# A state-space prologue with angles as odd half steps times turns, and all decays on ScalarE

**Profiler page.** One profiled execution on the slowest core, in us unless ns is written; L12 is line 12 of the kernel. 1 busy time (PEld: TensorE's weight loads), 2 busy tenths in 40 slices (PEclk: granted clock), 3 DMA queues, 4 the chain that ended last, 5 costly groups with the idle time before them and its releaser, 6 DMA issues. The chain is left out here.

```text
span 219.6 us, 4148 instructions; the slowest of 8 cores (217.6 to 219.6 us)
## 1 busy us (share of the span) xinstructions
PE 186.1 (85%) x1457; PEld 156.9 (71%) x1457; DVE 141.3 (64%) x442; ACT 140.6 (64%) x349; POOL 148.2 (67%) x124
## 2 busy tenths in 40 slices
PE   0099630567999999999999999989989999999995
PEld 0033110557989888998898889979967788888894
DVE  4999899799659678015526677577577163881611
ACT  2299995799788763546578958958958906750000
POOL 2000079999999999995736997997997984651000
PEclk9999796585699999999999999999999999999999
DMA  5970041000039505460089970740584005000202
GB/s 127 310 248 1 0 145 46 0 3 0 3 113 279 184 1 191 128 258 1 3 245 292 310 301 4 215 170 1 187 229 168 3 0 191 0 3 0 78 21 96
DMA packets 4628, 25.02 MB, mean 114 GB/s; under 512 B 640, under 2 KB 1024, under 8 KB 2048
## 3 DMA queue, kind: packets, MB, share of 16 engines
q1 hardware_dynamic: 4608, 24.76, 34.4%
HBM read 23.71 MB, written 1.05 MB: 113 GB/s over the span
## 5 line engine op out<-in xcount | busy, mean ns | idle before, releaser
L181 POOL TENSOR_TENSOR w_low<-w_raw,w_high 128x512 fp32r<-128x512 f32 x72 | 97.5, 1393 | 16.2 <-ACT w_high L166 16.2
L372 POOL TENSOR_TENSOR s_w<-s_g,s_e 128x512 f32<-128x512 f32 x16 | 21.7, 1382 | 26.1 <-ACT s_e L606 26.1
L166 ACT CAST w_high<-w_raw 128x2048 fp32r<-128x2048 f32 x19 | 36.0, 1903 | 0.0
L961 PE MATMUL banks<-x_high,w_low 128*128 128x256 f32 x128 | 33.0, 294 | 0.0
L961 PE MATMUL banks<-x_high,w_high 128*128 128x256 f32 x128 | 31.5, 282 | 0.0
L1174 ACT ACTIVATE at_scores<-at_scores,at_minima 128x128 f32<-128x128 f32 x64 | 24.8, 390 | 6.3 <-DVE at_minima L1277 6.3
L724 PE MATMUL banks<-s_w,s_v 128*64 128x64 f32 x256 | 16.5, 303 | 12.9 <-DVE s_v L545 10.2
L724 PEld LDWEIGHTS banks<-s_w,s_v 128*64 128x64 f32 x256 | 15.5, 210 | 14.6 <-DVE s_v L545 11.2
L961 PEld LDWEIGHTS banks<-x_high,w_low 128*128 128x128 f32 x128 | 24.3, 190 | 1.4 <-issue 1.2
L961 PEld LDWEIGHTS banks<-x_high,w_high 128*128 128x128 f32 x128 | 24.4, 191 | 0.1
L694 PE MATMUL banks<-mean_w 128*128 128x512 f32 x16 | 10.1, 799 | 11.4 <-DVE s_r L427 11.4
(11 more groups left out here) (213 smaller groups left out, 430.4 us busy)
## 6 DMA issues: line engine op xcount, KB each, us to landing
w_raw<-weights SPq DMA_DIRECT2D x20, 1024.0 KB, 7.9
out<-ff_result SPq DMA_DIRECT2D x3, 256.0 KB, 2.1
ff_lora_a_gate<-la_gate SPq DMA_DIRECT2D x1, 544.0 KB, 7.6
at_out_b<-out_b SPq DMA_DIRECT2D x1, 512.0 KB, 3.7
ff_base_b<-base_b SPq DMA_DIRECT2D x1, 512.0 KB, 4.7
ff_lora_b<-lora_bt SPq DMA_DIRECT2D x1, 512.0 KB, 8.3
s_pack<-pack SPq DMA_DIRECT2D x1, 448.0 KB, 5.4
out<-ff_result SPq DMA_DIRECT2D x2, 128.0 KB, 1.7
```

What stands on the lines that cost most here:

```text
L166: nc.scalar.copy(M.high[k][:, :], M.raw[k][:, :]).then_inc(S.w_high, 1)
L181: ins = nc.gpsimd.tensor_tensor(out=M.low[k][:, piece], in0=M.raw[k][:, piece], in1=M.high[k][:, piece].bitcast(F32), op=ALU.subtract)
L372: ins = ptt(out=w[k % NW][:, :, :, :], in0=spread(G[:, :, chunk(k)].rearrange("p c s -> p s c"), 3, NA), in1=spread(E[:, :, chunk(k)].rear ...
L961: ins = nc.tensor.matmul(*operands, start=(m == 0), stop=(m == ALL3 - 1))
```

**Old kernel.**

| | us |
|---|---|
| time before, median of 3 runs | 221.28 (221.04 to 221.47) |
| span of the profiled execution, slowest of 8 cores | 219.6 (cores 217.6 to 219.6) |
| TensorE busy in the profiled execution | 186.1 (85%) |
| GpSimd busy | 148.2 (67%) |
| VectorE busy | 141.3 (64%) |
| ScalarE busy | 140.6 (64%) |

**Task.**

```python
dt = exp(log_dt)                                # (128,)
A = -exp(inv_A_real) + 1j * A_imag              # (128, 64)
dtA = A * dt[:, None]
Cc = B * x * (exp(dtA) - 1.0) / A               # x: 16 x 128 x 64, complex
V = exp(dtA[:, :, None] * arange(1024))
h = 2.0 * einsum('chn,hnl->chl', Cc, V).real    # 16 x 128 x 1024
h = h + attention(layernorm(h))
h = h + feed_forward(layernorm(h))
```

**Patch.**

- The angle of a near lag is an odd half step (0.5, 1.5, ..., made on GpSimd) times a per-position turn `uc`, in one VectorE product into PSUM, instead of a sum of coarse and fine turns that were wrapped ahead; the coarse factors' angles are the same steps times `uw`, on VectorE instead of ScalarE.
- ScalarE takes exp of inv_A_real, and of the sum of the logs (`rough`), and makes all 16 coarse and 64 near decays from `rough`; VectorE's series of exp runs for dt alone, and its far multiply of 16 decays is gone.
- The second half of E1 goes through PSUM, its sine and its product after the first near chunk; the formula for G is regrouped into wider operations.
- ScalarE casts weight units 0 and 1 within the chunk loop; before, VectorE cast unit 0. The last two chunks' odd rows are copied by ScalarE, not VectorE.
- w1 and w2 become one tensor W of two parts; GpSimd adds the two for all 8 chunks (`APART` is empty), as it did before (`POOL_SUMS` holds all 8).
- 5 warm-up matmuls instead of 8; the first half's average waits for all turns to be made instead of for V of 6 chunks; the second low part waits for all chunks.

```diff
 NM = NB // 2
-NJ = 8
-NI = NM // NJ
 NV, NW, NR = 4, 4, 2
-LEAD = 11
-FIRST_COPY, MULTIPLIED = 24, 16
-POOL_SUMS = tuple(range(NCH))
-SHARED = (NCH - 2, NCH - 1)
+NEAR, FIRST_COPY = 29, 37
+APART = ()
 NQ = 4
-WARM_UP = 8
+WARM_UP = 5
...
+        link(nc.gpsimd.iota(M.odd_i[:, :], pattern=[[1, NM]], base=0, channel_multiplier=0))
+        link(nc.gpsimd.tensor_scalar(M.odd[:, :], M.odd_i[:, :], 1.0, 0.5, ALU.mult, ALU.add))
+        odd_cosines = M.odd[0:NSTATE, :].rearrange("p (m e) -> p m e", e=2)[:, :, 1]
+        nc.gpsimd.tensor_scalar(odd_cosines, odd_cosines, -1.0, None, ALU.mult).then_inc(steps_made, 1)
...
+            w = W[k % NW]
+            for r, (G, E) in enumerate(((G1, E1), (G2, E2))):
+                ins = ptt(out=w[:, r, :, :, :], in0=spread(G[:, :, chunk(k)].rearrange("p c s -> p s c"), 3, NA),
                           in1=spread(E[:, :, chunk(k)].rearrange("p a s -> p s a"), 2, CB), op=ALU.mult)
-            if k in POOL_SUMS:
+            if k not in APART:
                 link(ins)
-                ins = ptt(out=w1[k % NW][:, :, :, :], in0=w1[k % NW][:, :, :, :], in1=w2[k % NW][:, :, :, :], op=ALU.add)
+                ins = ptt(out=w[:, 0, :, :, :], in0=w[:, 0, :, :, :], in1=w[:, 1, :, :, :], op=ALU.add)
...
+        mark(logs_summed, tt(logs[:, :], inv_a, log_dt, ALU.add))
         for n in range(EXP_STEPS):
-            for h in range(2):
-                if n:
-                    after(expo[h])
-                mark(expo[h], exp_step(n, em[h], em_i[h], inp[:, h, :], ex[:, h, :]))
-        minus_ar, dt = ex[:, 0, :], ex[:, 1, :]
-        after(expo[0])
-        after(expo[1])
-        mark(sig_ready, stt(sig[:, :], minus_ar, -1.0, dt, ALU.mult, ALU.mult))
+            if n:
+                after(expo)
+            mark(expo, exp_step(n, em, em_i, log_dt, dt[:, :]))
...
+        mark(angle, ts(u64[:, :], u[:, :], 2.0 * NM, M.phase[:, 0:1], ALU.mult, ALU.add))
+        mark(f_chain, tt(f3[:, :], br, aim, ALU.mult))
+        after(angle)
+        mark(angle, ts(t0[:, :], u64[:, :], 2.0 * ROUND, 2.0 * ROUND, ALU.add, ALU.subtract))
...
-        mark(fine_chain, tt(fine_at, spread(u[:, :], 1, NJ), spread(M.steps[:, :], 2, SEQ), ALU.mult))
-        for i in range(NI):
-            ins = ts(coarse[:, i, :], u[:, :], float(NJ * i), M.phase[:, 0:1], ALU.mult, ALU.add)
-        mark(coarse_chain, ins)
+        mark(uw_ready, tt(uw, u64[:, :], t0[:, :], ALU.subtract))
+        mark(uc_ready, ts(uc, u[:, :], M.phase[:, 0:1], None, ALU.add))
...
+        def turn_e(h, out):
+
+            after(uw_ready)
+            mark(e_turned, tt(out, spread(M.odd[:, 0:NA], 2, HS), spread(uw[:, h * HS:(h + 1) * HS], 1, NA), ALU.mult))
+
+        def frac(h, at):
+
+            mark(e_whole, ts(whole_e[h], at, ROUND, ROUND, ALU.add, ALU.subtract))
             after(e_whole)
-            mark(frac_e, tt(channels(E1, h), whole_e[h], channels(E1, h), ALU.subtract))
...
-            total = turns(k).rearrange("p (i j s) -> p i j s", j=NJ, s=SC)
-            mark(summed, tt(total, spread(coarse[:, :, chunk(k)], 2, NJ), spread(fine[:, :, chunk(k)], 1, NI), ALU.add))
-
-        def decay_far():
-
-            dve.wait_ge(decayed, 1)
-            tt(dec[:, NB - MULTIPLIED:, :], dec[:, 0:MULTIPLIED, :], spread(dec_far, 1, MULTIPLIED), ALU.mult).then_inc(multiplied, 1)
+            mark(summed, tt(by_lag(turns(k)), spread(M.odd[:, :], 2, SC), spread(uc[:, chunk(k)], 1, NM), ALU.mult))
...
+        dve.wait_ge(steps_made, 1)
+        turn_e(0, channels(E1, 0))
+        after(f_chain)
+        tt(F[:, 0, :], f1[:, :], f0[:, :], ALU.subtract)
+        mark(f_chain, tt(F[:, 1, :], f2[:, :], f3[:, :], ALU.add))
+        after(e_turned)
+        frac(0, channels(E1, 0))
+        dve.wait_ge(tanh_ready, 1)
+        mark(den_chain, ts(less[:, :], tnh[:, :], -1.0, 1.0, ALU.mult, ALU.add))
+        after(den_chain)
+        mark(den_chain, stt(den[:, :], q0[:, :], 0.25, less[:, :], ALU.mult, ALU.mult))
+        after(den_chain)
+        mark(den_chain, nc.vector.reciprocal(den[:, :], den[:, :]))
+        after(den_chain)
+        after(f_chain)
+        mark(f_chain, tt(F[:, :, :], F[:, :, :], spread(den[:, :], 1, 2), ALU.mult))
         dve.wait_ge(trig, 2)
-        after(grown_chain)
-        tt(numr[:, :], grown[:, :], ch[:, :], ALU.mult)
-        mark(k_chain, stt(numi[:, :], grown[:, :], 2.0, half[:, :], ALU.add, ALU.mult))
+        mark(k_chain, tt(numr[:, :], tnh[:, :], ch[:, :], ALU.mult))
...
-        whole_turns()
         for k in range(3):
             add_turns(k)
-        decay_far()
-        for k in range(3):
-            wrap(k)
-        dve.wait_ge(multiplied, 1)
+        dve.wait_ge(e2_ready, 1)
+        turn_e(1, turned_e)
+        after(e_turned)
+        frac(1, turned_e)
+        wrap(0)
+        wrap(1)
+        dve.wait_ge(decayed, 1)
         multiply(0)
-        for k in range(NCH - 2):
+        wrap(2)
+        decay_e(1)
+        for k in range(NCH - 1):
             if k + 3 < NCH:
                 add_turns(k + 3)
             multiply(k + 1)
             if k + 3 < NCH:
                 wrap(k + 3)
-        multiply(NCH - 1)
-        mean_off(0)
-        weight_high_dve(nc, dve, M, S, 0)
+            if k == NCH - 3:
+                mean_off(0)
         scale(0)
...
+        for k in APART:
+            add_second_part(k)
+        dve.wait_ge(filled, NCH)
...
-            for odd_s in range(1 if k in SHARED else 2):
+            for odd_s in range(2):
...
         act.wait_ge(cols, 1)
-        nc.scalar.activation(M.spare[:, :], M.phase[:, 0:1], ACT.Tanh)
-        act.wait_ge(sig_ready, 1)
-        nc.scalar.activation(tnh[:, :], sig[:, :], ACT.Tanh, scale=0.5).then_inc(tanh_ready, 1)
+        nc.scalar.activation(M.spare[:, :], M.phase[:, 0:1], ACT.Exp)
+        act.wait_ge(in_sem, 16)
+        nc.scalar.activation(ar[:, :], inv_a, ACT.Exp).then_inc(ar_ready, 1)
+        act.wait_ge(logs_summed, 1)
+        nc.scalar.activation(rough[:, :], logs[:, :], ACT.Exp).then_inc(rough_ready, 1)
+        act.wait_ge(rough_ready, 1)
         for a in range(NA):
-            ins = nc.scalar.activation(dec_e[:, a, :], sig[:, :], ACT.Exp, scale=float(NB * a))
+            ins = nc.scalar.activation(dec_e[:, a, :], rough[:, :], ACT.Exp, scale=-float(NB * a))
         ins.then_inc(decayed_e, 1)
-
-        act.wait_ge(u32_ready, 1)
-        for a in range(NA):
-            ins = nc.scalar.activation(E1[:, a, :], u32[:, :], ACT.Identity, bias=M.phase[:, 0:1], scale=float(2 * a + 1))
-        ins.then_inc(e_phased, 1)
-        for b in range(LEAD):
-            nc.scalar.activation(dec[:, b, :], sig[:, :], ACT.Exp, scale=float(b))
+        for b in range(NEAR):
+            if b == NEAR - 4:
+                act.wait_ge(sig_ready, 1)
+                nc.scalar.activation(tnh[:, :], sig[:, :], ACT.Tanh, scale=0.5).then_inc(tanh_ready, 1)
+            decay(b)
+        act.wait_ge(u_ready, 1)
         nc.scalar.activation(half[:, :], u[:, :], ACT.Sin, scale=TWO_PI / 2).then_inc(trig, 1)
         nc.scalar.activation(ch[:, :], u[:, :], ACT.Sin, scale=TWO_PI / 2, bias=M.magic[:, 1:2]).then_inc(trig, 1)
-        for h in range(2):
-            act.wait_ge(frac_e, h + 1)
-            nc.scalar.activation(channels(E1, h), channels(E1, h), ACT.Sin, scale=-TWO_PI).then_inc(sin_e, 1)
-        for b in range(LEAD, NB - MULTIPLIED):
-            nc.scalar.activation(dec[:, b, :], sig[:, :], ACT.Exp, scale=float(b))
+        act.wait_ge(frac_e, 1)
+        nc.scalar.activation(channels(E1, 0), channels(E1, 0), ACT.Sin, scale=-TWO_PI).then_inc(sin_e, 1)
+        for b in range(NEAR, NB):
+            ins = decay(b)
             if b == FIRST_COPY:
                 e_swapped(0)
-        nc.scalar.activation(dec_far, sig[:, :], ACT.Exp, scale=float(NB - MULTIPLIED)).then_inc(decayed, 1)
-        rounds(0)
+            if b == NB - 6:
+                rounds(0)
+        ins.then_inc(decayed, 1)
         rounds(1)
+        sines(0)
         rounds(2)
-        for k in range(3):
-            sines(k)
+        act.wait_ge(frac_e, 2)
+        nc.scalar.activation(turned_e, turned_e, ACT.Sin, scale=-TWO_PI).then_inc(sin_e, 1)
+        sines(1)
+        sines(2)
         for k in range(NCH - 3):
             rounds(k + 3)
             if k == 0:
                 e_swapped(1)
+                weight_high(nc, act, M, S, 0)
             else:
                 leave(k - 1)
+            if k == 2:
+                weight_high(nc, act, M, S, 1)
             sines(k + 3)
         leave(NCH - 4)
         nc.scalar.activation(M.spare[:, :], M.phase[:, 0:1], ACT.Sqrt)
         square(0)
         leave(NCH - 3)
         root(0)
-        act.wait_ge(S.w_high, 1)
-        weight_high(nc, act, M, S, 1)
...
-                pe.wait_ge(v_ready, NCH - 2)
+                pe.wait_ge(summed, NCH)
...
-            pe.wait_ge(freed_odd, len(SHARED))
```

(181 more changed lines are left out.)

4 lines of the change are left out of this document (removed).

**Outcome.** Faster: a run takes 0.72% less time than it did.

| | before | after |
|---|---|---|
| time, median, us | 221.04 (219.91 to 221.47, 5 runs) | 219.16 (219.06 to 219.33, 5 runs) |
| ratio to before, 95% interval | | 0.9928 (0.9900 to 0.9955) |
| span of the profiled execution, us | 219.6 | 217.5 |
| VectorE busy, us | 141.3 | 130.8 |
| ScalarE busy, us | 140.6 | 143.0 |

What follows compares the result with a forecast made beforehand. TensorE was taken to wait on a serial ScalarE and VectorE chain, then on ScalarE pacing the chunks. Average 4.4 us earlier plus 0.7 behind it gave some 5.1 us: 221.3 - 5.1 = 216.2 us, range 214.2 to 218.3.

Steps and rivals of the forecast that it cites:

- The first product at about 31 us: Prologue: ScalarE starts its decays at about 4 us, 80 take 16.5 us; first product about 31 us, 10 us earlier.
- GpSimd's start near 22 us: Chunk loop: GpSimd, needing 4.0 us a chunk, starts near 22 us instead of 28.84.
- the end of its parts near 55 us: GpSimd's last part comes near 55 us and holds nothing up.
- The first chunk on TensorE at 34.6 us: After the first product: second half of the coarse factors goes ahead of the first chunk, which starts at 34.6 us.
- ScalarE's 15.7 us from there to the average: First chunk to average: copy and sine 1.6, two casts 3.8, four loops less waits 10.3; average at 50.3 us.
- The clock of the average: First layer-norm average: if TensorE ran it at full speed, about 2 us instead of 3.73, the time would be 214.5 us.
- 0.7 us more behind the average: Average to dense part: VectorE no longer casts a weight or copies odd rows, given 0.7 us.
- The strongest way to no gain: Casts and copies, 3.8 + 1.6 us, fall wholly on ScalarE's loop, product only 5 us earlier: 221.5 us; same 0.03, slower 0.04.

**Why the prediction had the direction right and the size wrong.**

**The main cause of what was measured.** The first near product (the first chunk's sines times their decays) ends 9.64 us earlier, 31.31 instead of 40.95 us, and 5.3 us of the time hang on ScalarE starting its decays from the rough scale at 4.28 us: with them started at 8.57 us from the exact scale the kernel took 224.43 us instead of 219.16. But between that product and the first layer-norm average the new order spends 21.3 us (31.31 to 52.59) where the old one spent 13.8 (40.95 to 54.76). ScalarE paces this part, and two things were put on it. It waits 2.55 us for the swap of the coarse factors' second half, which now runs right before the chunk loop with TensorE at half clock; with TensorE kept busy ahead of it the kernel took 217.69 us. And two weight casts, 3.81 us, sit in the loop; with both back outside it took 214.28 us. The remaining 1.1 us were not tried apart; the sines of the second and third chunk, 1.26 us from 31.27 us on, now stand behind the first product, where the old order had them done at 40.45 us, ahead of its end. So 9.6 us of lead became 2.2 at the average and 1.9 in the time. On the median core it became 0.9, because the average now runs at half clock on all eight cores (3.46 to 3.79 us), where before it did so on one.

**The first product at about 31 us: right.** It ended at 31.31. Pricing 80 decays at 0.206 us each from the old rows held, since ScalarE was the chain: 16 coarse ones took 3.30 us. GpSimd's start near 22 us (21.94) and the end of its parts near 55 us (it turned to the weights at 55.27) held too.

**The first chunk on TensorE at 34.6 us: wrong, and this is the step that failed.** It started at 36.81, 5.5 us behind the first product instead of the 3.6 us of the forecast, which put nothing on the 12.5 us in which TensorE would have no work ahead of the second swap. The swap took 3.78 us (33.10 on) at a granted clock of 0.50, the 1.2 GHz level; the first swap, right behind the warm-up matmuls, took 1.99 us. With TensorE kept at work the second took 1.98 us and the first chunk started at 35.17, 3.7 us behind the product, nearly as forecast. What this cost is ScalarE's wait and not TensorE's late chunk: with the first cast put into that wait the chunk still started at 36.81 us, but the average at 50.76 instead of 52.59, and the kernel took 217.36 us. The old trace had shown both prices for this operation, 3.65 us for the first half and 1.95 for the second:

```profile
23.99 3.65 PE L700 MATMUL banks<-s_e,swap 128*128 128x512 f32 x4 [2.55 <-DVE s_e L501]
...
28.83 1.95 PE L700 MATMUL banks<-s_e,swap 128*128 128x512 f32 x4 [1.19 <-ACT s_e L606]
```

Over the eight cores of that trace the first half took anything from 1.98 to 3.78 us. The Trainium skill, on the page "TensorE: Matmul & The Clock Gate", section "What's actually happening", has the array's clock at one of two rates, the lower one when it has been idle; the trace agrees, with 0.50 from 33 to 37 us in the kernel after, and 1.00 in the same stretch with the array kept busy.

**ScalarE's 15.7 us from there to the average: right in sum, with luck in its parts.** It was 15.78 (36.81 to 52.59), and the two casts, forecast at 3.8, had been counted. But 1.6 us had been set for a copy and a sine and 10.3 for four turns of the loop with some waits taken off. The turns had no waits to give up and took 11.0 us without the cast (12.93 with it, 39.63 to 52.56), and the sine is part of the first of them: one term was 0.7 us too small and the other 0.6 too large.

**The clock of the average: read on one core only.** The forecast took the 3.73 us of the slowest core as the old price of the average and a run at full speed as a chance to gain. On the other seven cores it had run at full speed already, in 2.05 us, and after the change it runs there in 3.46 to 3.79. With the casts in ScalarE's loop TensorE waits 2.52 us ahead of the fifth chunk, which the average follows; with both casts outside, the average took 2.05 us on all eight cores.

**0.7 us more behind the average: wrong.** The time from the average to the first projection was 12.02 us before and 12.08 after, on cores where the average took 3.73 and 3.78 us. VectorE's weight cast and the copies of the odd rows, which the change took from it, had lain beside this path, not on it. On the seven other cores before the change this time was 10.51 to 10.57 us, so there some 1.5 us were lost.

The sum: 5.1 forecast and 2.1 in the profiles (217.00 to 214.91). Of the 3.0 us missing, 2.2 are the late first chunk (0.3 of it the product, 1.9 the swap) and 0.7 the gain behind the average that was not there. With the swap at full clock the time, 217.69 us, would have lain within the range that had been forecast, 214.2 to 218.3.

**The strongest way to no gain** had been put as a first product only 5 us earlier, with the casts and copies, 5.4 us, wholly on ScalarE: 221.5 us, though its own terms (221.3 - 5 + 5.4) give 221.7. The run with the decays from the exact scale is nearly that case, with the product 4.45 us earlier, and took 224.43 us; that way was underpriced by over 2 us; ScalarE's wait for the swap, left out there too, is part of it.

What stays open is how the rest of the first product's lead, 4.45 us without the rough scale, divides between the turns made in one product, the dropped phase products and the shorter series of exp. They were not run apart.

**What to carry to other kernels.**

A lead won in a prologue is worth what reaches the engine that paces the next stage: follow it from event to event, and ask at each what that engine now waits for and what was put on it. A matmul that follows a gap on TensorE needs both prices in the sum, also when the gap is one that the change opens: behind 12.5 us without work the four swap matmuls took 3.38 to 3.78 us on every core of the four kernels that had that gap, and behind 2.6 to 4.0 us in the kernel before anything from 1.98 to 3.78. Here it was enough to fill the pacing engine's wait with work that it had to do anyway: the cast ahead of the copy took 217.36 us, behind it 219.16. Work moved to an engine because that engine looks no busier than the others can still land in the one loop that it paces. And where the time goes by the slowest of eight cores, its trace may show a price that the others do not pay: look at the same row on all of them before it enters a sum.

**What had not been expected of the hardware.**

Taking 3.81 us of casts out of ScalarE's loop gave 4.88 us. Of this 3.44 us is the earlier start of the first average; the rest is TensorE's clock in it. The average, 16 matmuls in a row, takes 3.78 us at one level and 2.05 at the other; the chunk matmuls hardly show it, 2.09 us for one chunk in one case and 2.05 in the other. Which level the average meets differs from core to core:

| kernel | first average, us, on the 8 cores | TensorE's waits ahead of chunks 3, 4 and 5 and of the average, us, slowest core |
|---|---|---|
| before | 2.05 on seven, 3.73 on one | 1.41, 0.63, 0.65, 0.59 |
| after | 3.46 to 3.79 | 1.64, 0.73, 2.52, 0.65 |
| after, TensorE kept busy ahead of the swap | 2.46 to 3.79 | 1.63, 0.70, 2.58, 0.58 |
| after, decays from the exact scale | 3.53 to 3.79 | 1.69, 0.78, 2.56, 0.59 |
| after, first cast in ScalarE's wait | 2.05 on four, 2.56 to 3.79 on four | none, 0.71, 2.53, 0.56 |
| after, both casts outside the loop | 2.05 | none, 0.73, 0.71, 0.63 |

Where both long waits stood ahead of the average (about 1.6 and 2.5 us), it was slowed on all 24 cores; without either, on none of 8. But the waits alone do not decide it, nor does what came before them. In the kernel before, two cores came to the average alike, one from 10.22 us without work ahead of its first chunk and waits of 1.41, 0.63, 0.65 and 0.59 us, the other from 10.24 us and waits of 1.43, 0.64, 0.74 and 0.61; from 51 to 54.5 us the first had a granted clock of 0.50 and the second of 1.00, and the average took 3.73 and 2.05 us. And unbroken work from the swap through the third chunk, 33.27 to 42.98 us with both casts outside and 33.10 to 42.81 with one cast in the wait, went with a fast average on all eight cores in the first case and on four in the second. What puts one core at the lower level and its neighbour at the higher, these runs do not show.
